# Attention-stage transfers on ScalarE's queue, SyncE for accumulator flushes alone, five accumulators, moved bias additions

**Profiler page.** The page is one execution under the profiler, slowest core; times in us unless marked ns, Lnnn a source line. Parts: engine busy times, 40 slices in busy tenths (PEclk is TensorE's granted clock), DMA queues, the critical chain, the costliest instruction groups (busy, mean ns, idle before and its releaser), DMA issues.

```text
span 4010.7 us, 80213 instructions
## 1 busy us (share of the span) xinstructions
PE 3555.1 (89%) x20662; PEld 1820.4 (45%) x20662; DVE 2433.4 (61%) x5411; ACT 1208.6 (30%) x2194; POOL 2158.7 (54%) x2217
## 2 busy tenths in 40 slices
PE   6379998999999998899899998988988999989899
PEld 2235544554545554444444434443443444345455
DVE  5655555555555544466676666667666756675676
ACT  0233334333333332211221221122112212222676
POOL 1207777777777777555555555555555655552000
PEclk9689999999999998898899899899999989999999
DMA  2111111121111111366666566556666656664353
GB/s 82 58 64 55 55 55 45 45 66 45 55 55 44 55 45 44 106 207 179 185 199 207 176 184 203 182 179 213 197 190 187 212 187 188 190 211 158 137 202 137
DMA packets 244392, 529.78 MB, mean 132 GB/s; under 512 B 78421, under 2 KB 78549, under 8 KB 239513
## 3 DMA queue, kind: packets, MB, share of 16 engines
q0 software_dynamic: 124928, 303.70, 26.3%
q1 hardware_dynamic: 110616, 205.18, 14.4%
q10 hardware_dynamic: 8448, 16.78, 1.2%
HBM read 420.83 MB, written 104.66 MB: 131 GB/s over the span
## 4 chain that ended last, share of the span: by engine, by line
PE 47%; issue 18%; DVE 16%; SPq 8%; DMA 5%; ACT 4%; DVEq 2%; ACTq 0%
PE ps L1457 18%; PE ps L1558 6%; DMA agg_d<-arena 4%; PE ps L1736 4%; PE ps L1646 4%; PE ps L1655 3%; SPq L513 3%; PE ps L1869 3%; SPq L512 3%; DVE nmax L1265 2%; DVE arena L1187 1%; PE ps L1534 1%; DVE slots L1072 1%; DVE nmax L1129 1%; PE ps L1547 1%
## 5 line engine op out<-in xcount | busy, mean ns | idle before, releaser
L658 POOL DMA_INDIRECT arena<-h_d,slots x1152 | 1112.2, 965 | 869.4 <-PE ps L1646 561.8
L650 POOL DMA_INDIRECT slots_d<-edge x1024 | 1005.8, 982 | 467.7 <-issue 334.8
L1198 DVE SCALAR_TENSOR_TENSOR arena<-arena,keep,ps 128x512 f32<-128x512 f32 x576 | 429.0, 745 | 407.8 <-SPq L520 252.6
L1646 PE MATMUL ps<-arena 128*64 128x512 f16 x3456 | 500.3, 408 | 90.5 <-DVE arena L1187 90.0
L1457 PE MATMUL ps<-arena 128*128 128x512 f16 x1536 | 362.1, 390 | 30.4 <-ACT arena L743 28.9
L1457 PE MATMUL ps<-arena,w_s 128*128 128x512 f16 x1536 | 357.6, 384 | 23.8 <-DVE arena L1343 22.4
L1655 PE MATMUL ps<-w_s,arena 128*128 128x512 f16 x1536 | 355.3, 384 | 16.8 <-DVE arena L1219 15.2
L1187 DVE SCALAR_TENSOR_TENSOR arena<-lane_ids,slots 128x128 f16<-128x128 f32 x1156 | 352.3, 347 | 0.2 <-DVE slots L1359 0.2
L773 ACT ACTIVATE arena<-ps 128x512 f32<-128x512 f32 x256 | 138.7, 595 | 611.7 <-PE ps L1727 611.6
L1646 PEld LDWEIGHTS ps<-arena 128*64 128x64 f16 x3456 | 161.1, 113 | 336.6 <-DVE arena L1187 149.2
L1736 PEld LDWEIGHTS ps<-kv,arena 128*128 128x128 f32 x2048 | 293.1, 232 | 26.1 <-ACT arena L773 16.9
(11 more groups left out here) (235 smaller groups left out, 4530.0 us busy)
## 6 DMA issues: line engine op xcount, KB each, us to landing
arena<-h_d,slots POOLq DMA_INDIRECT x1152
arena<-qT_d SPq DMA_DIRECT2D x17, 1024.0 KB
arena<-xn_d SPq DMA_DIRECT2D x17, 1024.0 KB, 5.5
agg_d<-arena SPq DMA_DIRECT2D x129, 128.0 KB
arena<-in_x SPq DMA_DIRECT2D x16, 1024.0 KB
xn_d<-arena SPq DMA_DIRECT2D x16, 1024.0 KB, 4.3
qT_d<-arena SPq DMA_DIRECT2D x16, 1024.0 KB, 3.9
h_d<-arena SPq DMA_DIRECT2D x16, 1024.0 KB
```

The lines of the kernel that those rows point to most:

```text
L650: pool.indirect_dma_start(out=slots_d, out_offset=bass.IndirectOffsetOnAxis(ap=addr[:, c:c + 1], axis=0), in_=rec[:, c, :], in_offset=None ...
L658: pool.indirect_dma_start(out=ring[:, gr % GS, t, :], out_offset=None, in_=h_d, in_offset=bass.IndirectOffsetOnAxis(ap=slots[:, gr * GT + ...
L1198: vec.scalar_tensor_tensor(acc[:, k % AR, :], acc[:, (k - 1) % AR, :], keep[:, bass.ds(s, 1)], ps[:, SEG0 + k % 2, :], ALU.mult, ALU.add). ...
L1646: ins = mm(ps[u * LANES:(u + 1) * LANES, SEG0 + k % 2, :], oh[:, k % 2 * SUP + u, p, :], ring[:, gr % GS, k % GSUP * SUP + u, q * D:(q + 1 ...
```

**Timings so far.**

| | before |
|---|---|
| median of 3 runs | 4009.29 us (4008.51 to 4022.38) |
| profiled execution | 4012.4 us, span 4010.7 us |
| TensorE busy (PE) | 3555.1 us, 89% |
| VectorE busy (DVE) | 2433.4 us, 61% |
| GpSimd busy (POOL) | 2158.7 us, 54% |
| ScalarE busy (ACT) | 1208.6 us, 30% |
| DMA, mean | 132 GB/s |
| mean granted clock of TensorE | 0.936 |
| attention stage, 1730 to 3560 us: TensorE busy | 1656.67 of 1830.00 us, granted clock 0.94 |

**Reference program.**

```python
def reference(x, src, dst, edge_weight, ...):
    xn = layernorm(x)                                              # 8192 x 512
    # graph: 131072 edges; the kernel orders them by src itself
    agg = segment_sum(edge_weight[:, None] * (xn @ Wg.T)[dst], src, 8192)
    # attention: 8 heads of 64, 256 random features
    h = layernorm(xn) * g1 + be1
    q, k, v = heads(h @ Wqkv + bqkv)
    fq = exp(q @ Pmat - rowmax(q @ Pmat)) / 16;  fk = the same of k
    att = (fq @ (fk.T @ v)) / (fq @ (sum(fk) + 1e-6))
    y = xn + merge(att) @ Wproj + bproj
    y = y + gelu((layernorm(y) * g2 + be2) @ W1 + b1) @ W2 + b2
    x = x + agg + y
    # 512 x 512 lower triangles
    return x + gelu(layernorm(x) @ tril(F1).T + fb1) @ tril(F2).T + fb2
```

**Change tried.** Both loads and both stores of the attention stage are issued by ScalarE. SyncE runs through all segments of a chunk with no other wait between. There are five accumulators instead of four; their number no longer has to divide the 16 segments of the last chunk. b2 is added to the second half of y later, and to the first half after both of its down products are taken (semaphore `yb_made`, made for this); bproj is added to xn earlier.

```diff
@@ -59 +59 @@
 GT = 2
 YR = 4
 GS = 5
-AR = 4
+AR = 5
 TILES = E // P + BLOCKS
 SUPERS = TILES // SUP
 SEG = -(-SUPERS // (CHUNKS - B1))
...
@@ -70 +70 @@
 MMB = 4
 OHB = 4
 PBD_CLEARED, EARLY_CONSTS, ALL_CONSTS = 1, 14, 22
-assert GROUPS % GS == 0 and SEG % AR == 0 and SEG_LAST % AR == 0 and GT % SUP == 0
+assert GROUPS % GS == 0 and SEG % AR == 0 and GT % SUP == 0
 
 
 
...
@@ -473 +473 @@
             sp.dma_start(xnb, xn_v[:, 0, :, :]).then_inc(xnb_loaded, 16)
 
 
-            def load_q(i):
-                sp.wait_ge(exp_made, (i + 1) * MS + CHUNKS * MS)
-                sp.dma_start(qTb.rearrange("p h k n -> p (h k n)"), qT_v[:, (i + 1) % CHUNKS, :]).then_inc(qb_loaded, 16)
-
-            def load_xn(i):
-                sp.wait_ge(x1_made, i * NT + NT)
-                sp.dma_start(xnb, xn_v[:, (i + 1) % CHUNKS, :, :]).then_inc(xnb_loaded, 16)
-
             def store_y(i):
-                sp.wait_ge(y_made, i * NT + 2)
+                sp.wait_ge(yb_made, i + 1)
                 sp.dma_start(y_v[:, i, 0:2, :], x1[:, 0:2, :]).then_inc(y_stored, 16)
 
             def store_y3(i):
                 sp.wait_ge(y_made, i * NT + NT)
                 sp.dma_start(y_v[:, i, 2:NT, :], y23).then_inc(y3_stored, 16)
-            load_q(0)
-            load_xn(0)
-
             sp.wait_ge(scattered, 16 * COLS)
             sp.dma_start(slots[:, 0:TILES, :], slots_d.rearrange("(p t) f -> p t f", p=P)).then_inc(slots_loaded, 16)
             sp.dma_start(f1_raw, wide(f1T)).then_inc(ffn_loaded, 16)
...
@@ -502 +491 @@
                 sp.dma_start(agg_d[bass.ds(row, LANES), :], acc[u * LANES:(u + 1) * LANES, a, :])\
                     .then_inc(agg_stored[u], 16)
 
-            def flush(i, start, stop):
-                if start == stop:
-                    return
-                with sp.Fori(start // AR, stop // AR) as r:
+            def flush_at(i, r, a):
+
+                s = (i - B1) * SEG + (r * AR + a)
+                hold(sp, acc_made, s + (ACC_CREDIT + 1))
+                up = sp.value_load(block_of[0:1, 0, bass.ds(s, 1)], min_val=0, max_val=2 * BLOCKS - 1)
+                down = sp.value_load(block_of[0:1, 1, bass.ds(s, 1)], min_val=0, max_val=2 * BLOCKS - 1)
+                for u, flagged in ((0, up), (1, down)):
+                    with sp.If(flagged > BLOCKS - 1):
+                        hold(sp, agg_stored[u], flagged * 16)
+                        store_block(u, flagged, a)
+                    with sp.If(flagged < BLOCKS):
+                        hold(sp, agg_stored[u], flagged * 16 + AGG_CREDIT)
+                sp.sem_inc(acc_saved, 1)
+
+            with sp.Fori(B1, CHUNKS - 1) as i:
+                with sp.Fori(0, SEG // AR) as r:
                     for a in range(AR):
-                        s = (i - B1) * SEG + (r * AR + a)
-                        hold(sp, acc_made, s + (ACC_CREDIT + 1))
-                        up = sp.value_load(block_of[0:1, 0, bass.ds(s, 1)], min_val=0, max_val=2 * BLOCKS - 1)
-                        down = sp.value_load(block_of[0:1, 1, bass.ds(s, 1)], min_val=0, max_val=2 * BLOCKS - 1)
-                        for u, flagged in ((0, up), (1, down)):
-                            with sp.If(flagged > BLOCKS - 1):
-                                hold(sp, agg_stored[u], flagged * 16)
-                                store_block(u, flagged, a)
-                            with sp.If(flagged < BLOCKS):
-                                hold(sp, agg_stored[u], flagged * 16 + AGG_CREDIT)
-                        sp.sem_inc(acc_saved, 1)
-
-            def b_chunk(i, count):
-
-                f1, f2, f3, f4 = (seg_before(count, p) // AR * AR for p in ("m1", "f7", "d2", "y"))
-                flush(i, 0, f1)
-                store_y(i - 1)
-                flush(i, f1, f2)
-                load_q(i)
-                flush(i, f2, f3)
-                load_xn(i)
-                flush(i, f3, f4)
-                store_y3(i - 1)
-                flush(i, f4, count)
-            with sp.Fori(B1, CHUNKS - 1) as i:
-                b_chunk(i, SEG)
-            b_chunk(CHUNKS - 1, SEG_LAST)
+                        flush_at(i, r, a)
+            with sp.Fori(0, SEG_LAST // AR) as r:
+                for a in range(AR):
+                    flush_at(CHUNKS - 1, r, a)
+            for a in range(SEG_LAST % AR):
+                flush_at(CHUNKS - 1, SEG_LAST // AR, a)
 
             def y_load(c):
                 if c >= YR:
...
@@ -549 +529 @@
                 sp.wait_ge(out_made, NT * (c + 1))
                 sp.dma_start(out_v[:, c, :, :], x2b[:, c % YR, :, :]).then_inc(out_stored[c % YR], 16)
 
-            sp.wait_ge(qb_loaded, 16 * (CHUNKS + 1))
-            sp.wait_ge(xnb_loaded, 16 * (CHUNKS + 1))
+            sp.wait_ge(qb_loaded, 16 * CHUNKS)
+            sp.wait_ge(xnb_loaded, 16 * CHUNKS)
             sp.wait_ge(z2_made, CHUNKS * NT)
             sp.wait_ge(y_stored, 16 * (CHUNKS - 1))
             sp.wait_ge(y3_stored, 16 * (CHUNKS - 1))
...
@@ -789 +769 @@
                     feature_exp(i, u)
                     if u in (9, 13):
                         att_high(i, (u - 9) // 4)
+                if not first:
+                    hold(act, yb_made, i)
+                    act.dma_start(y_v[:, i - 1, 0:2, :], x1[:, 0:2, :]).then_inc(y_stored, 16)
+                if not last:
+                    hold(act, exp_made, i * MS + (CHUNKS * MS + MS))
+                    act.dma_start(qTb.rearrange("p h k n -> p (h k n)"), qT_v[:, i + 1, :]).then_inc(qb_loaded, 16)
                 att_high(i, 2)
                 att_high(i, 3)
                 hold(act, rows_made, i + 1)
...
@@ -796 +782 @@
                     a.activation(z2[:, t, :], x1[:, t, :], ACT.Identity, bias=shift[:, t:t + 1], scale=rstd[:, t:t + 1])\
                         .then_inc(z2_made, 1)
 
+                if not last:
+                    hold(act, x1_made, i * NT + NT)
+                    act.dma_start(xnb, xn_v[:, i + 1, :, :]).then_inc(xnb_loaded, 16)
                 for k in range(KB):
                     act.wait_ge(tr_full, i * KB + (k + 1))
                     a.activation(h2T[:, 0, k, :], ps[:, TR0 + k % 2, :], ACT.Copy).then_inc(hi_made, 1)
+                if not first:
+                    hold(act, y_made, i * NT)
+                    act.dma_start(y_v[:, i - 1, 2:NT, :], y23).then_inc(y3_stored, 16)
                 act.dma_start(z2, x_v[:, i, :, :]).then_inc(xres_loaded, 16)
                 for j in range(JB):
                     if j >= MMB:
...
@@ -1242 +1234 @@
                 vec.scalar_tensor_tensor(y, bank, 1.0 / WS, y, ALU.mult, ALU.add)\
                     .then_inc(y_made, 1)
 
-            def add_b2(i):
+            b2_rows = brow[:, 1, :].unsqueeze(1).broadcast_to([P, 2, D])
+
+            def add_b2_late(i):
 
                 hold(dve, y0_made, i * NT + NT)
-                row = brow[:, 1, :].unsqueeze(1).broadcast_to([P, 2, D])
-                vec.tensor_tensor(x1[:, 0:2, :], x1[:, 0:2, :], row, ALU.add)
-                link(vec.tensor_tensor(y23, y23, row, ALU.add))
+                link(vec.tensor_tensor(y23, y23, b2_rows, ALU.add))
+
+            def add_b2_taken(i):
+
+                hold(dve, y_made, i * NT + 2)
+                vec.tensor_tensor(x1[:, 0:2, :], x1[:, 0:2, :], b2_rows, ALU.add).then_inc(yb_made, 1)
 
             def add_x(i, t):
 
...
@@ -1301 +1298 @@
                     if not first:
                         take_down(i - 1, t)
                 fill("f1")
-                if not first:
-                    add_b2(i - 1)
                 down_step(0)
                 fill("m0")
                 fill("f3")
-                divide(0)
-                fill("n0")
-                down_step(1)
-                fill("m1")
                 hold(dve, xnb_loaded, i * 16 + 16)
                 vec.tensor_tensor(xnb, xnb, brow[:, 0, :].unsqueeze(1).broadcast_to([P, NT, D]), ALU.add)\
                     .then_inc(xb_made, 1)
+                divide(0)
+                fill("n0")
+                if not first:
+                    add_b2_late(i - 1)
+                down_step(1)
+                fill("m1")
                 fill("f4")
                 att_low(0)
+                if not first:
+                    add_b2_taken(i - 1)
                 fill("f5")
                 divide(1)
                 fill("n1")
...
@@ -1412 +1411 @@
             last = CHUNKS - 1
             dve.wait_ge(ffn_high, 1)
             low(flat(f1_s[:, 1]), flat(f1_raw), flat(f1_s[:, 0]), ffn_low)
-            add_b2(last)
+            add_b2_late(last)
             take_down(last, 0)
             take_x(0)
             dve.wait_ge(ffn_high, 2)
             low(flat(f2_s[:, 1]), flat(f2_raw), flat(f2_s[:, 0]), ffn_low)
             take_down(last, 1)
+            add_b2_taken(last)
             root(0)
             take_down(last, 2)
             take_x(1)
```

(4 more changed lines are left out.)

**After the run.** Run time went down by 5.1%.

The changed kernel takes 3803.7 us (median of 4 runs, 3796.8 to 3807.1) beside 4008.9 us for the kernel before. The ratio is 0.9486, with a 95% interval of 0.9451 to 0.9521: 205 us less, where 94 were forecast.

A forecast was written before the change was run, and what follows sets the result against it. The prediction took TensorE to bound the attention stage, waiting by name nearly only for VectorE. Its terms summed as 4009 - 68 - 27 - 4 + 5 = 3915 us, range 3868 to 3962.

The forecast's parts named there:

- 4 us of denser work at a better clock: Attention stage, TensorE: gain of 4 us taken for denser work at a better clock than the granted 0.94.
- 68 us for one-hots: TensorE's 90.0 us wait for VectorE's one-hot matrices (L1646 on L1187): three quarters, 68 us, would go.
- 27 us for the bank of the down product: TensorE's 37.7 us wait before the feature products (L1722 on L1242): moving the bias additions would recover 27 us.
- 2.7 us of wait for the bank in a chunk: Before the feature products: two bias additions (1.23 and 1.22 us) would make up nearly all of the 37.7 us.
- Why SyncE was late: SyncE's in-order queue: 150.2 us before the second result store, 57.9 before the xn load, 69.2 for accumulator-block landings.
- the second result store: SyncE's queue: claimed to stand 150.2 us before this store, which the change takes out of the queue.
- The fifth accumulator: SyncE's 69.2 us of landing waits: it would cover one more segment, about 3.4 us, of them.
- ScalarE and its queue: Four more issues a chunk at about 0.38 us and a later-landing residual load: 5 us against the change together.
- The way to the other side: ScalarE's queue: 1.5 MB ahead delays residual load some 4 us in 14 chunks, nothing recovered: about 4035 us; slower 0.03.

**Why the prediction was wrong.**

- **The main cause of the 205 us.** In the kernel before, TensorE waited 2 to 4 us at up to two places of a chunk: before a feature product, for an output bank of the down product that VectorE freed late, as it first made the two additions of b2; and before a segment product, for a one-hot matrix that VectorE made late, as SyncE released accumulators late. Each such wait cost itself, and often 10 to 14 us at half clock behind it. The change removes nearly all of both. Over the same 13 chunks TensorE's idle time fell by 93 us (173.3 to 79.9) and its busy time, for the same 9414 matmuls, by 104 us (1614.3 to 1509.8), with the granted clock going from 0.94 to 1.00 and the time at half clock from 222 to 3 us. Of the 222 us, 119 lay behind the 13 waits for the bank (8 stretches of 10 to 14 us, 5 of 3 us) and 99 behind 11 waits for one-hots.

- **The step that failed** is the term "4 us of denser work at a better clock". It measured 104 us in 13 chunks. The prediction named a better clock, but not that a short wait brings half clock on, and did not read its size from the trace: 0.94 over 1787.6 us already says that some 215 us ran at half clock, and windows of 5 us would have shown the falls right behind waits. With ten matmuls a chunk whose result nobody reads (30.3 us of added work in 13 chunks) put in the place of the wait behind the additions, in the changed kernel with the additions back at their old places, the time fell from 3894.3 to 3839.8 us. The wait shrank by 28.8 us, about what the added work took, and half clock went from 150 to 7 us: the gain is the clock's.

- **The waits** were forecast at 68 us for one-hots and 27 us for the bank of the down product, 95 us in all; idle time fell by 93 us. By parts it was 48 us (84.6 to 36.7) for one-hots, 35 us (37.7 to 3.1) for the bank, and 14 us (15.2 to 0.9) of a wait for the freed banks of the projection that the sum did not hold; 6 us went the other way, as TensorE waited 6.7 instead of 0.4 us for gathered rows. The parts were off in both directions, and that their sum held was luck. The forecast's 2.7 us of wait for the bank in a chunk were 2.9 us (37.7 us in 13 waits), of which the two additions explain 2.45 us.

- **Which wait belongs to which part.** With the additions of b2 and bproj back at their old places in the changed kernel the wait for the bank was 37.4 us again and the time 3894.3 us, 91 us more: 30 us idle and 65 us busy in 13 chunks. The two additions were not tried apart. The queue move alone (loads and stores of the attention stage on ScalarE's queue, all else as before) gave 3884.3 us from about 4006 us, with 53 us less idle. The two gains do not add: the bias move made to the kernel before gave 3872.3 us, and together (with four accumulators) they gave 3820.5 us. Each alone already took over half of the half clock away (222 to 24 us with the bias move, to 99 us with the queue move), and it can't be taken away twice. In the run with the bias move the store of the first half also had to stand later in SyncE's queue, which ended SyncE's wait at it, so it relieved both places.

- **Why SyncE was late** held only in part. The prediction had it stand before the second result store; it was the first (134.8 us in 13 chunks at L486, the store of the first half of y). The stand made long waits: in one chunk the store left at 2548.25 us, VectorE got its accumulator at 2552.33 us after 4.26 us of waiting, and TensorE its one-hot at 2553.65 us. But it did not make their sum. With the bias additions moved in the kernel before, SyncE no longer stood there at all, and VectorE still waited 247.4 us for releases instead of 239.0 us, with the longest wait 3.7 us instead of 5.3 us. What the prediction left out is SyncE's own time, the window less all that SyncE waited for: 1525 us in both of these kernels, 1442 us with the queue move alone, where VectorE waited 106.8 us, and 1426 us in the changed kernel. How much of the difference is the issuing of transfers and how much the loop cut into pieces around them stays open.

- **The fifth accumulator** was forecast to take up landing times. With four instead of five the changed kernel took 3820.5 instead of 3803.7 us, and TensorE's wait for one-hots rose by 4 us only; the intervals of the two ratios overlap. With the additions at their old places the kernel with five was not faster (3894.3 and 3884.3 us). It is no main cause, and how much it helps stays open.

- **ScalarE and its queue** cost nearly nothing, as forecast (5 us): the residual load landed a median 11.2 us after its issue (11.0 us before), and VectorE waited for it 4.7 us instead of 1.5 us in 13 chunks. The way to the other side, this load holding the chunk back, did not come.

- **The levels of the clock.** Behind a wait of 2.01 us the granted clock stood at 0.50, 1.2 GHz, until some 11 us later, and it was 1.00 in the changed kernel at the same product. The clock that a place is granted thus hung on what TensorE had done just before. The Trainium skill, "TensorE: Matmul & The Clock Gate", section "What's actually happening", says that the gate is set by how busy TensorE has been recently and has the levels 1.2 and 2.4 GHz; the traces agree. The same section puts the penalty of the first ramp to full clock at under 1% of a typical kernel's span. What counted here was clock lost again and again in the middle of a stage: half of 222 us, about 111 us of 4009 us or 2.8%.

**What to carry to other kernels.**

Where TensorE bounds the kernel and its mean granted clock over a stage is below 1.00, read the clock in windows of a few microseconds and look at what stood idle just ahead of each fall; a wait of 2 us can cost 7 us or more (here 2.0 us and half of 10 us). Price a removed wait as the wait plus half of the half-clock stretch behind it, and when two waits are near each other expect that the gains of two remedies do not add. In a queue that releases buffers, keep nothing in order that waits for another part of the work, and count the queue's own time for each release beside its waits. On the engine that feeds TensorE, keep additions that nobody waits for behind the one that frees a bank.

**What the runs showed of the hardware that was not expected.**

- Waits of TensorE of 2 to 4 us, mostly once or twice in 137 us, kept 222 of 1787.6 us at half clock. Most of it was in stretches of 10 to 14 us, in which TensorE was busy nearly throughout; in the two read in detail it worked on the attention product, 7.09 instead of 3.79 us for 32 matmuls. Not every such wait was followed by a long stretch: with the queue move alone the wait for the bank came in all 13 chunks (32.7 us), 7 times with a stretch of 10 to 14 us behind it, twice with one of 3 us and 4 times with none; with five accumulators beside it the wait was 37.4 us, and a stretch of 10 us or more followed in 11 of 13 chunks. What decides between the two is not shown.
- Matmuls that nobody needs made the kernel faster: 130 of them, 30.3 us of busy time, took 54 us off the changed kernel with the additions at their old places, when they filled a wait, and 45 us off the kernel before.
- 3 MB a chunk moved from SyncE's queue to ScalarE's moved the median landing of the 1 MB load that was already there from 11.0 to 11.2 us only.
